# Value products that also make the softmax sums, a division one step later, and causal masks from products of 64 rows

### What is the reference?

```python
scores = einsum('bhtd,bhsd->bhts', q, k) * scale
scores = where(causal, -inf, scores)
attn = softmax(scores, axis=-1)
out = einsum('bhts,bhsd->bhtd', attn, v)
out = out.transpose(0, 2, 1, 3).reshape(B, T, H * Dh) @ Wo.T
```

### Which lines change?

The right-hand operand of `values` now holds, for each head, 8 columns of v and 8 columns of ones, so that one product gives both values and sums; `sums` is gone. The results lie in o_ps by pairs of heads, values and sums in turns of 8 rows. ScalarE copies them to SBUF as before, SyncE writes them to DRAM and reads them back as two tiles with like rows, and reciprocal, product and projection come a step later (role d in place of e). The pipeline has one more step, and eight steps are unrolled ahead of the loop in place of four. In the two causal stages each mask is added by two products of 64 rows in each of the two halves of the array (`half_masks`), the second one over half of the columns; the banded and the differential stage keep `masks`. The differential stage is changed in the same way but for the masks.

```diff
 def attention_stage(...):
-        v_pad = [st.sb(f"v_pad{i}", [P, VT, 4, 4, 40]) for i in range(2)]
+        v_pad = [st.sb(f"v_pad{i}", [P, VT, 4, 2, 4, 2 * HD]) for i in range(2)]
+        o_in_rows = [st.sb(f"o_in_rows{i}", [P, 2, SEQ]) for i in range(2)]
         def roles(s):
-            return [s - k if active(s - k) else None for k in (0, 2, 3, 4)]
+            return [s - k if active(s - k) else None for k in (0, 2, 3, 4, 5)]
         def run(eng, step):
-            for s in range(4):
-                step(s, s)
-            with eng.Fori(1, NBATCH // 4) as i:
+            for s in range(8):
+                step(s, s % 4)
+            with eng.Fori(2, NBATCH // 4) as i:
...
-            for s in range(NBATCH, NBATCH + 4):
+            for s in range(NBATCH, NBATCH + 5):
                 step(s, s % 4)
...
+            def sort(e):
+                sp.wait_ge(sem("evacuated"), e + 1)
+                if e >= 1:
+                    sp.wait_ge(sem("o_read"), 64 * e)
+                if e >= 2:
+                    sp.wait_ge(sem("normed"), e)
+                sp.dma_start(o_rows[:, :, :, :].rearrange("i k d c -> (i k d) c"),
+                             o_sb[:, :, :].rearrange("p b c -> p (b c)")).then_inc(sem("o_written"), 16)
+                sp.wait_ge(sem("o_written"), 16 * (e + 1))
+                for k in (1, 0):
+                    for b in range(2):
+                        sp.dma_start(o_in_rows[e % 2][64 * b:64 * b + 64, k, :], o_rows[:, k, :, SEQ * b:SEQ * b + SEQ]
+                                     ).then_inc(sem("o_read"), 16)
+            for s in range(NBATCH + 4):
+                if s >= 4:
+                    sort(s - 4)
+                if s < NBATCH:
+                    stack(s, s % NSTACK)
...
+            for i in range(2):
+                ones = v_pad[i][:, :, :, :, 0:4:3, HD:2 * HD].rearrange("p t i b k d -> p (t i b) k d")
+                pool.memset(ones, 1.0).then_inc(sem("consts_set"), 1)
...
+            def half_masks(x, mask, order):
+                for n, half in enumerate(order):
+                    cols = slice(0, P) if n == 0 else slice(64 * half, 64 * half + 64)
+                    for u in range(2):
+                        r = slice(SLOT * u, SLOT * u + SLOT)
+                        pe.matmul(x[:, u, :].rearrange("p (a n) -> p a n", n=P)[:, 0:3:2, cols], halves[r, half, :],
+                                  mask[r, half, :, cols], start=(n == 0), stop=False)
...
-                        mm = pe.matmul(o_ps[rows, 0, cols], v[:, t, i, own], pr, start=(j == 0 and t == 0),
-                                       stop=(j == 3 and t == VT - 1))
+                        mm = pe.matmul(o_ps[rows, j // 2, cols], v[:, t, i, own], pr, start=(j % 2 == 0 and t == 0),
+                                       stop=(j % 2 == 1 and t == VT - 1))
                 mm.then_inc(sem("o_done"), 1)
-            def sums(j):
-                own = ones[:, :, :].rearrange("p g c -> p (g c)")[:, 32 * j:32 * j + 32]
-                for t in range(1 if band else 2):
-                    for i in range(4):
-                        rows = slice(32 * i, 32 * i + 32)
-                        mm = pe.matmul(o_ps[rows, 1, P * t:SEQ], own, prob[j % 2][:, i, SEQ * t:SEQ * t + SEQ - P * t],
-                                       start=(j == 0 and t == 0), stop=(j == 3 and (band or t == 1)))
-                mm.then_inc(sem("summed"), 1)
...
                 if b is not None:
                     values(b, bp, 3)
-                    sums(3)
...
-            def divide(e):
-                dve.wait_ge(sem("evacuated"), after(e, 1, 1))
-                dve.reciprocal(rec[:, :], o_sb[:, 1, :]).then_inc(sem("inverted"), 1)
+            def divide(e, o):
+                dve.wait_ge(sem("o_read"), after(e, 64, 64))
+                dve.reciprocal(rec[:, :], o[:, 1, :]).then_inc(sem("inverted"), 1)
```

More of the change, by code:

```diff
@@ L302, in attention_stage @@
         ident_b = st.sb("ident_b", [P, P], BF16)
-        mask_s = st.sb("mask_s", [P, 2 * P], BF16)
-        mask_t = st.sb("mask_t", [P, 2 * P], BF16)
+        mask_s = st.sb("mask_s", [P, 2 * P] if band else [P, 2, 2, P], BF16)
+        mask_t = st.sb("mask_t", [P, 2 * P] if band else [P, 2, 2, P], BF16)
+        halves = st.sb("halves", [P, 2, P], BF16) if not band else None
         pick = st.sb("pick", [P, NH, P], BF16)
-        ones = st.sb("ones", [P, 4, 40])
         hb = [st.sb(f"hb{i}", [P, KLEN]) for i in range(NSTACK)]
@@ L336, in attention_stage @@
         loads = [(wq[:, :], w["wq"]), (wk[:, :], w["wk"]), (wv[:, :], w["wv"]), (wo[:, :], w["wo"]),
-                 (ident_b[:, :], w["ident_b"]), (pick[:, :, :], w["pick"]), (mask_s[:, :], w["mask_s"]),
-                 (mask_t[:, :], w["mask_t"]), (ones[:, :, :], w["ones"])]
+                 (ident_b[:, :], w["ident_b"]), (pick[:, :, :], w["pick"]), (mask_s[:], w["mask_s"]),
+                 (mask_t[:], w["mask_t"])]
         if band:
@@ L393, in stack @@
                             sp.dma_start(to, of).then_inc(sem("stacked"), 16)
-            for b in range(NBATCH):
-                stack(b, b % NSTACK)
+            def sort(e):
[16 more added lines that the diff above has]
+                    stack(s, s % NSTACK)
             sp.wait_ge(sem("stacked"), NBATCH * NREAD)
+            sp.wait_ge(sem("o_read"), 64 * NBATCH)
         @block.gpsimd
@@ L451, in wait_for_slot @@
                         return
-                    if n == 17 and (f is not None or e is not None):
+                    if n == 17 and (f is not None or d is not None):
                         if f is not None:
@@ L455, in wait_for_slot @@
                             pe.wait_ge(sem("m_copied"), after(f, 1, 1))
-                        if e is not None:
-                            pe.wait_ge(sem("updated"), after(e, 1, 2))
+                        if d is not None:
+                            pe.wait_ge(sem("updated"), after(d, 1, 2))
                         return
@@ L585, in step @@
                         wait_for_slot(s, 1 + 2 * k)
-                        masks(slot[(1 + 2 * k) % 3], mask_s)
+                        if band:
+                            masks(slot[(1 + 2 * k) % 3], mask_s)
+                        else:
+                            half_masks(slot[(1 + 2 * k) % 3], mask_s, (0, 1))
                     if b is not None:
                         wait_for_slot(s, 2 + 2 * k)
-                        masks(slot[(2 + 2 * k) % 3], mask_t)
+                        if band:
+                            masks(slot[(2 + 2 * k) % 3], mask_t)
+                        else:
+                            half_masks(slot[(2 + 2 * k) % 3], mask_t, (1, 0))
                     if f is not None:
@@ L597, in step @@
                             values(b, bp, k // 2 - 1)
-                        if k >= 2 and k % 2 == 1:
-                            sums(k // 2 - 1)
-                if f is not None or e is not None:
+                if f is not None or d is not None:
                     wait_for_slot(s, 17)
@@ L603, in step @@
                     project_v(hb[fp])
-                if e is not None:
-                    project_out(e)
+                if d is not None:
+                    project_out(d)
                 if b is not None:
                     values(b, bp, 3)
-                    sums(3)
                 if f is not None:
@@ L618, in step @@
             def step(s, r):
-                p, f, b, e = roles(s)
+                p, f, b, e, d = roles(s)
                 if e is not None:
-                    act.wait_ge(sem("summed"), after(e, 4, 4))
                     act.wait_ge(sem("o_done"), after(e, 4, 4))
                     if later(e, 1):
-                        act.wait_ge(sem("normed"), after(e - 1, 1, 2))
+                        act.wait_ge(sem("o_written"), after(e - 1, 16, 16))
                     act.activation(o_sb[:, :, :], o_ps[:, :, 0:SEQ], ACT.Copy).then_inc(sem("evacuated"), 1)
@@ L629, in step @@
                         if k % 2 == 0 and (k >= 4 or later(b, 1)):
-                            act.wait_ge(sem("summed"), after(b, 4, k // 2 - 1))
+                            act.wait_ge(sem("o_done"), after(b, 4, k // 2 - 1))
                         x = slot[(2 + 2 * k) % 3]
@@ L738, in step @@
                         dve.tensor_reduce(neg[:, 2 * k:2 * k + 2, :], x, AX.X, ALU.max, negate=True).then_inc(sem("maxed"), 1)
[L739 to L744, removed]
+                    if d is not None and k == 1:
+                        divide(d, o_in_rows[(r + 1) % 2])
+                    if d is not None and k == 2:
+                        normalise(d, o_in_rows[(r + 1) % 2])
+                    if d is not None and k == 3 and nan_guard:
+                        guard(d)
                 if f is not None:
                     cut_maxima(f)
-                if e is not None:
-                    update(e)
+                if d is not None:
+                    update(d)
```

(123 more changed lines are left out.)

81 lines of the change are left out of this document (39 added, 42 removed).

### What did one profiled run look like?

How to read it: one execution, slowest core, us unless ns; L and a number is a source line. 1 busy time by engine, 2 the same in 40 slices (tenths; PEclk the granted TensorE clock), 3 DMA queues, 4 the chain that set the end, 5 groups by cost and what they waited for, 6 DMA issues and landing times. The chain is left out here.

```text
span 4089.2 us, 83429 instructions
## 1 busy us (share of the span) xinstructions
PE 3259.5 (80%) x32545; PEld 1839.6 (45%) x32545; DVE 2098.0 (51%) x4489; ACT 1556.0 (38%) x3101; POOL 842.6 (21%) x883
## 2 busy tenths in 40 slices
PE   4999558866999699958999997997488886699744
PEld 2555344532555344425555553442255552355433
DVE  2666462323444422235555553225699997466452
ACT  2444202213333322223433444336687783344410
POOL 1111006812110144422212111330100000211003
PEclk8999679976898799969999997998599998799857
DMA  2221015312221233322222211222200002222024
GB/s 80 66 52 44 7 33 173 45 30 58 57 56 33 73 97 95 96 48 40 46 46 37 49 18 50 70 67 84 66 12 7 12 7 84 70 59 57 21 57 107
DMA packets 256357, 226.02 MB, mean 55 GB/s; under 512 B 100762, under 2 KB 207012, under 8 KB 251716
## 3 DMA queue, kind: packets, MB, share of 16 engines
q1 hardware_dynamic: 242884, 210.67, 19.6%
q0 software_dynamic: 13120, 10.27, 1.9%
HBM read 161.03 MB, written 59.81 MB: 54 GB/s over the span
## 5 line engine op out<-in xcount | busy, mean ns | idle before, releaser
L632 ACT ACTIVATE att_prob<-att_slot 128x768 f32<-128x768 f32 (+1 forms) x384 | 284.0, 740 | 459.8 <-PE att_slot L525 315.2
L738 DVE TENSOR_REDUCE att_neg<-att_slot 128x6 f32<-128x768 f32 (+1 forms) x384 | 329.7, 861 | 239.8 <-PE att_slot L500 147.6
L1210 DVE TENSOR_REDUCE att_neg<-att_slot 128x6 f32<-128x768 f32 x256 | 244.7, 956 | 227.6 <-PE att_slot L1006 224.0
L1131 ACT ACTIVATE att_prob<-att_slot 128x768 f32<-128x768 f32 x256 | 207.6, 811 | 331.2 <-PE att_slot L1020 331.1
L2846 PE MATMUL e_g_ps<-main_hT,e_in_gate_w 128*128 (+1 forms) x528 | 269.7, 596 | 3.4 <-PEq L1827 2.2
L2858 PE MATMUL e_out_ps<-e_hid,e_in_down_w 128*128 128x512 f32 x528 | 266.6, 596 | 3.6 <-POOL e_hid L2892 3.6
L2892 POOL TENSOR_TENSOR e_hid<-e_mid,e_weight 128x512 f32<-128x512 f32 x128 | 161.9, 1265 | 230.4 <-PE e_out_ps L2858 137.3
L2905 DVE TENSOR_TENSOR e_mid<-e_act,e_u_ps 128x512 f32<-128x512 f32 x128 | 88.2, 689 | 229.9 <-PE e_u_ps L2849 221.1
L1726 DVE TENSOR_TENSOR ssm_moved<-ssm_kept,ssm_feed_ps 128x256 f32<-128x256 f32 x512 | 187.3, 402 | 8.2 <-PE ssm_feed_ps L1601 8.2
L1720 DVE SCALAR_TENSOR_TENSOR ssm_kept<-ssm_decay_ps,ssm_states 128x256 f32<-128x256 f32 x512 | 189.2, 406 | 1.5 <-DVE ssm_states L1731 0.8
L483 PE MATMUL att_slot<-att_mask_t,att_ident_b 128*128 128x256 bf16 x768 | 150.6, 278 | 44.4 <-DVE att_neg L738 38.1
(11 more groups left out here) (573 smaller groups left out, 6796.9 us busy)
## 6 DMA issues: line engine op xcount, KB each, us to landing
e_weight<-spread_rows SPq DMA_DIRECT2D x256, 128.0 KB, 3.0
stack_rows<-att_parts SPq DMA_DIRECT2D x192, 96.0 KB, 2.3
e_weight<-spread_rows SPq DMA_DIRECT2D x64, 256.0 KB, 3.3
att_qst<-stack_rows SPq DMA_DIRECT2D x96, 96.0 KB
att_kst<-stack_rows SPq DMA_DIRECT2D x96, 96.0 KB
att_qst<-stack_rows SPq DMA_DIRECT2D x96, 64.0 KB
att_kst<-stack_rows SPq DMA_DIRECT2D x96, 64.0 KB
diff_q<-att_parts SPq DMA_DIRECT2D x64, 96.0 KB, 1.9
```

The source lines that it names most:

```text
L632: act.activation(prob[(k // 2) % 2][:, 2 * (k % 2):2 * (k % 2) + 2, :], x[:, :, 0:SW], ACT.Exp, scale=SCALE).then_inc(sem("exped"), 1)
L738: dve.tensor_reduce(neg[:, 2 * k:2 * k + 2, :], x, AX.X, ALU.max, negate=True).then_inc(sem("maxed"), 1)
L1131: act.activation(prob[(k // 2) % 2][:, 2 * (k % 2):2 * (k % 2) + 2, :], slot_of("t", k)[:, :, 0:SW], ACT.Exp, scale=SCALE).then_inc(sem("e ...
L1210: dve.tensor_reduce(neg[:, :, k, :], x, AX.X, ALU.max, negate=True).then_inc(sem("maxed"), 1)
```

### How fast was the old version?

| | value |
|---|---|
| time, median of 3 | 4090.01 us |
| profiled execution: its time, its span | 4091.1 us, 4089.2 us |
| TensorE busy over the span | 3259.5 us (80%) |
| VectorE, ScalarE, GpSimd busy | 51%, 38%, 21% |
| 100 to 395 us (first causal stage): TensorE busy, VectorE busy, ScalarE busy, granted clock | 271.8 us, 186.8 us, 122.0 us, 0.98 |
| 1885 to 2465 us (differential stage): the same | 532.5 us, 327.6 us, 237.7 us, 0.98 |
| 3560 to 3860 us (last causal stage): the same | 272.1 us, 174.6 us, 124.4 us, 0.99 |
| line 550, the sums outside the differential stage | 154.2 us in 2560 products |
| stack_rows written: issue to landing | 2.3 us |

### What was predicted before the run?

TensorE was taken to bound the four attention stages. Gains of 90 us (causal), 22 (banded) and 27 (differential), less 35 for DRAM trips and memsets, made about 104 us less: 3986 us, range 3930 to 4045.

### Faster or slower?

New time over old: 0.9743, so faster.

The changed kernel takes 3981.77 us (median of four executions, 3975.66 to 3996.2) against 4088.71 us: a ratio of 0.9743, 95% interval 0.9724 to 0.9763. By the ratio it is 105 us less, with 97 to 113 us in the interval. The forecast was 3986 us.

What follows compares the result with a forecast made beforehand.

Steps and rivals of the forecast that it cites:

- The sums: Four attention stages: dropping the products with ones gains 110 us: 61 in the causal stages, 22 banded, 27 differential.
- The masks: Two causal stages, 32 batches: half masks side by side take about 0.4 us for 0.54, gaining 0.9 us a batch.
- The unrolling: Eight steps ahead of the loop in place of four: no price in the prediction's sum, time unchanged at 4089 us.
- The stage ends: End of each of four attention stages: the results' trip through DRAM is exposed, about 8 us each, 32 us lost.
- the extra memsets: Added memsets of the changed kernel: some 3 us lost, counted with the trips through DRAM.
- The way to a slower time that the prediction named: Round trip and stacking on SyncE's queue outlast the step; TensorE waits about 3 us a batch: 4120 us; slower 0.06.

### Why was the prediction right, and where its terms were off?

The time on record, 3986 us, lies 4 us from the measured 3982 us, and the range held it. The main cause is the one given: TensorE bounds the attentions, and the products of the probabilities with ones are gone from it. With the value products made twice, so that TensorE does the old sums' work again in the new kernel, the time rises by 85 us, from 3981.8 to 4066.8. That the sum came so close is luck, though: the sums were priced 25 us too high and the masks 6, and the loop's 17 us were not in the sum at all.

*The sums: 110 us forecast, 85 measured.* By stage, in the profiles of that run and of the changed kernel: 45 us in the two causal stages together (forecast 61), 30 in the banded (forecast 22), 8 in the differential (forecast 27). The mechanism was right: VectorE's maximum ends the iteration once the product is gone. The size was wrong in several places. In mid-step I counted 0.25 us for each of two sums, from the kernel before, where an iteration with a product took 1.94 us and one that waits in its place 1.72. With half masks the later of the two is worth 0.16 us (1.73 us with the value products doubled, 1.57 without) and the earlier one nothing (2.17 and 2.18 us), because VectorE, which divides there, ends that iteration later than TensorE does. The clock took some too: six of the 20 full steps of the two causal stages away from the loop's end last 18.7 to 19.3 us in place of 17.7, some 7 us together, and with the products doubled none does, all taking 19.2 to 19.4. In the banded stage I took a sum for half as long as the causal 0.79 us; it lasts 0.57 us (1131.16 to 1131.73 us before), so that stage gave more than forecast.

The differential stage gave least. There I priced the sums by the wait for the maximum alone and left out the projections, which pass through the same three slots. TensorE's timeline of that stage, before:

```profile
2182.76 0.38 PE L993 MATMUL att_slot<-att_mask_s,att_ident_b 128*128 128x256 bf16 x2 [0.48 <-ACT att_y_sb L1146]
...
2191.71 0.38 PE L993 MATMUL att_slot<-att_mask_s,att_ident_b 128*128 128x256 bf16 x2 [0.41 <-DVE main_xT L2952]
```

and after:

```profile
2135.20 0.38 PE L1048 MATMUL att_slot<-att_mask_s,att_ident_b 128*128 128x256 bf16 x2 [1.27 <-ACT att_y_sb L1187]
...
2143.95 0.38 PE L1048 MATMUL att_slot<-att_mask_s,att_ident_b 128*128 128x256 bf16 x2 [1.21 <-DVE main_xT L2993]
```

Each of these waits, for a projection's slot, grew by 0.8 us, the length of the sum that used to stand ahead of it: two of the seven sums in mid-step give nothing. TensorE's clock fell there too, from a mean granted 0.99 to 0.96. This stage as a whole gained 7 us (710.9 to 704.2), as much as with the unrolling alone (704.3): what the sums gave there went into its longer end.

*The masks: 29 us forecast, 23 measured*, with the causal masks put back to products of 128 rows. The pair of masks shrank by 0.20 us, from 0.54 to 0.34, more than I had supposed (0.54 to 0.4). Two things made that: the halves run side by side, the second pair of them over half of the columns, and the change from 128 rows to the scores' 48 costs less. From the start of the second whole mask to the first score it is 0.31 us, though the first whole mask takes 0.23; from the second half mask it is 0.16 us (236.81 to 236.97 us in the timeline after). The Trainium skill, TensorEngine Tiling (Array Packing), Key Properties, says that changing the tiling mode drains TensorE; the 0.31 against 0.23 agrees.

Of 0.20 us in 256 iterations, 51 us, less than half arrives. VectorE's maximum ends many of the iterations anyway. The clock dips in the kernel with half masks and not in the one with whole masks. And in every full step VectorE now meets GpSimd. With half masks, GpSimd's subtraction (`att_rest`) starts 0.04 us before VectorE's product of values and reciprocals (`att_o_norm`), and the product takes 1.39 us:

```profile
229.42 1.15 POOL L451 TENSOR_TENSOR att_rest<-att_qk,att_parts 128x512 f32<-128x512 f32 x1 [3.43 <-ACT att_parts L665]
229.46 1.39 DVE L714 TENSOR_TENSOR att_o_norm<-att_o_in_rows,att_rec 128x256 f32<-128x256 f32 x1
229.60 0.34 PE L516 MATMUL att_slot<-att_mask_t,att_halves 64*128 64x256 bf16 x4 [0.57 <-DVE att_neg L765]
...
231.78 0.34 PE L516 MATMUL att_slot<-att_mask_t,att_halves 64*128 64x256 bf16 x4 [1.17 <-DVE att_neg L765]
```

With whole masks GpSimd starts 0.11 us after it, and it takes 0.41 us:

```profile
231.47 0.41 DVE L715 TENSOR_TENSOR att_o_norm<-att_o_in_rows,att_rec 128x256 f32<-128x256 f32 x1
231.58 1.30 POOL L451 TENSOR_TENSOR att_rest<-att_qk,att_parts 128x512 f32<-128x512 f32 x1 [3.80 <-ACT att_parts L666]
231.61 0.39 PE L509 MATMUL att_slot<-att_mask_t,att_ident_b 128*128 128x256 bf16 x2 [0.36 <-DVE att_neg L766]
...
233.33 0.39 PE L509 MATMUL att_slot<-att_mask_t,att_ident_b 128*128 128x256 bf16 x2 [0.40 <-DVE att_neg L766]
```

So that iteration lasts 2.18 us with the shorter masks and 1.72 with the longer ones: 0.46 us lost in each of 22 steps, some 10 us. The long product stands in 22 of 32 batches of the changed kernel's causal stages, and in none with whole masks. No run moved one of the two instructions alone.

*The unrolling: nothing forecast, 17 us measured.* The step that failed was to look at the four more unrolled steps as bookkeeping. Where one round of the loop goes over into the next, TensorE does nothing for 3.72 us (196.3 to 200.0 us in the first causal stage before) and then runs for 6 us at the lower clock, so that the step takes 26.41 us in place of 20.0; the eight such places of the old kernel differ, with 3.0 to 3.7 us of standing still. The unrolled kernel has one of them in each stage where there were two. With only that changed in the old kernel it took 4071.6 us in place of 4088.4.

*The stage ends: 32 us forecast, 29 read from the traces, with another make-up.* From the last copy of the results to the next stage's first product the four stages take 58.2 us after and 28.9 before. The first causal stage, before:

```profile
419.29 0.60 ACT L625 ACTIVATE att_o_sb<-att_o_ps 128x512 f32<-128x512 f32 x1 [2.07 <-PE att_o_ps L550]
...
423.27 1.19 PE L565 MATMUL att_slot<-att_o_in,att_wo 128*128 128x256 f32 x2 [4.05 <-DVE att_o_in L698]
...
425.51 2.04 PE L181 MATMUL n0b_mean<-main_xT,main_ones_over_d 128*128 128x512 f32 x2 [1.06 <-PEq L286]
```

and after:

```profile
376.77 0.60 ACT L652 ACTIVATE att_o_sb<-att_o_ps 128x512 f32<-128x512 f32 x1 [0.98 <-PE att_o_ps L575]
...
379.34 0.67 PE L590 MATMUL att_slot<-att_o_in,att_wo 128*128 128x256 f32 x2 [2.64 <-DVE att_o_in L725]
...
383.82 1.75 DVE L705 RECIPROCAL att_rec<-att_o_in_rows 128x256 f32<-128x256 f32 x1 [3.29 <-DMA att_o_in_rows<-o_rows]
...
387.17 1.19 PE L590 MATMUL att_slot<-att_o_in,att_wo 128*128 128x256 f32 x2 [7.16 <-DVE att_o_in L725]
...
389.43 2.90 PE L181 MATMUL n0b_mean<-main_xT,main_ones_over_d 128*128 128x512 f32 x3 [1.06 <-PEq L287]
```

12.7 us from copy to norm, where it was 6.2. The wait for the DMA is 3.29 us of that. The rest is the later division itself: two batches are now divided one after the other at the end, the last but one (projected at 379.34) and the last (387.17). With the trip through DRAM taken away the four ends still took 40.4 us, so 18 of the 29 us are the trip's and 11 the extra step's. The 3 us put down for the extra memsets were not measured by themselves.

*The way to a slower time that the prediction named*, that SyncE's one queue would make TensorE wait for stacks, fell: apart from one wait of 24 us in the differential stage, which the kernel before has too, TensorE waited for GpSimd's laying out of stacks 8.6 us in all, three times and in that stage only, and without the trip the kernel took 3975.5 us, no clear difference.

Together: 85 + 23 + 17 - 29 = 96 us against 105 measured (97 to 113). The remainder is of the size of the runs' own scatter, but part of it is that the sums and the masks overlap. By ScalarE's copies of the results, a full causal step at the full clock takes 20.0 us before, 18.2 with the sums gone and whole masks, 19.25 with half masks and the value products doubled, and 17.7 with both changes. So the sums alone are worth 1.8 us (forecast 1.9), the masks alone 0.75 (forecast 0.9) and both 2.3; taken back one at a time from the changed kernel, as in these runs, they show 1.55 and 0.5. The dips of the clock, which stand in neither of those two runs, are charged to both.

### What carries over to other kernels?

Price work that is taken off a saturated engine iteration by iteration: an iteration is worth only the difference to what ends it next, and everything that shares its buffers belongs in that look (a product of 0.79 us gave 0.16 us in one place of the step, and nothing ahead of a projection's slot or of VectorE's division). Two changes that shorten the same iteration are priced together, not added (1.8 and 0.75 us a step gave 2.3). Look also at what an earlier start makes coincide: the shorter masks put a VectorE product beside GpSimd's work, and it took 1.39 us in place of 0.41. And read a diff's bookkeeping, such as how many steps stand ahead of a loop, as a change with a price: look at what the trace shows at the loop's end.

### What did the runs show of the hardware?

The passage from one round of a loop to the next cost TensorE 3.72 us of standing still and then 6 us at 1.2 GHz of its 2.4 (granted clock 0.50), between steps at the full clock: 26.41 us for a step that takes 20.0 elsewhere.

A VectorE product of two tiles in SBUF took 1.39 us in all 22 batches in which a GpSimd subtraction of tiles in SBUF had started 0.04 us before it, and 0.41 us in the 22 (with whole masks) in which that one started 0.11 us after it.

A busy TensorE with many short waits can lose the full clock without a long gap. In the step from 148.70 to 167.50 us of the kernel after, four waits for VectorE of 0.53, 0.56, 0.57 and 1.17 us came ahead of a value product of 1.51 us where others take 0.86, and the mean granted clock of the step is 0.91. The Trainium skill, TensorE: Matmul & The Clock Gate, A second HAM failure mode: psum-queue depth-cycling, tells of such short idle times between groups of matmuls that make the clock go back and forth; this trace agrees. In a later step, with the same four waits (0.53, 0.56, 0.57 and 1.17 us from 225 to 232 us), the clock stayed at 1.00, so waits of that length alone don't settle it. Such dips came in 6 of the 20 full causal steps away from the loop's end, and in none of the 20 with whole masks or with the value products doubled, where the wait of 1.17 us is one of 0.40 and of 0.28 us. What decides in which steps it comes stays open.
